# Attention context computed transposed from divided probabilities, on one core

**Profile.** The page is one execution under the profiler, slowest core; times in us unless marked ns, Lnnn a source line. Parts: engine busy times, 40 slices in busy tenths (PEclk is TensorE's granted clock), DMA queues, the critical chain, the costliest instruction groups (busy, mean ns, idle before and its releaser), DMA issues. The chain is left out here.

```text
span 2985.8 us, 63193 instructions
## 1 busy us (share of the span) xinstructions
PE 2844.6 (95%) x21971; PEld 2737.2 (92%) x21971; DVE 1851.6 (62%) x3027; ACT 1509.4 (51%) x3989; POOL 1498.7 (50%) x1492
## 2 busy tenths in 40 slices
PE   5999999999999999999999948997999999999996
PEld 4999999999999999999999938997999999999993
DVE  3566566666656566565656535664677777777764
ACT  4555555455454545545455425665545545445540
POOL 4344443544435354443445434552677767777760
PEclk8999999999999999999999969998999999999999
DMA  4001010110101001010100134553666766666799
GB/s 147 19 27 47 26 47 25 35 39 26 47 26 47 25 32 42 26 47 26 47 25 28 35 106 116 150 149 94 207 210 204 213 213 204 207 213 204 253 316 343
DMA packets 276738, 320.70 MB, mean 107 GB/s; under 512 B 17304, under 2 KB 275608, under 8 KB 276504
## 3 DMA queue, kind: packets, MB, share of 16 engines
q1 hardware_dynamic: 267320, 307.17, 33.1%
q10 hardware_dynamic: 9344, 12.59, 1.1%
HBM read 260.97 MB, written 58.72 MB: 107 GB/s over the span
## 5 line engine op out<-in xcount | busy, mean ns | idle before, releaser
L1672 PE MATMUL u_bank<-x_in,x_w 128*128 128x256 f32 x4608 | 574.1, 283 | 5.7 <-DVE x_w L1766 5.7
L1672 PEld LDWEIGHTS u_bank<-x_in,x_w 128*128 128x128 f32 x4608 | 569.2, 192 | 5.8 <-issue 5.8
L1034 POOL TENSOR_TENSOR hT_lo<-h_tmp,hT_hi 128x512 fp32r<-128x512 f32 x192 | 251.8, 1312 | 432.5 <-DVE hT_hi L883 431.3
L1835 POOL TENSOR_TENSOR x_aT<-x_act,x_aT 128x512 fp32r<-128x512 f32 x128 | 299.4, 2339 | 182.0 <-ACT x_aT L1743 182.0
L365 PE MATMUL m_bank<-yT_hi,w_hi 128*128 128x256 f32 x1152 | 340.9, 296 | 0.7
L1734 ACT ACTIVATE x_gelu<-u_bank,x_b1T 128x256 f32<-128x256 f32 x256 | 121.9, 476 | 409.7 <-PE u_bank L1672 409.7
L1831 POOL TENSOR_TENSOR x_w<-expert_raw,x_w 128x768 fp32r<-128x768 f32 x128 | 274.0, 2141 | 104.0 <-DVE x_w L1774 104.0
L365 PE MATMUL m_bank<-yT_hi,w_lo 128*128 128x256 f32 x1152 | 322.8, 280 | 0.0
L365 PE MATMUL m_bank<-yT_lo,w_hi 128*128 128x256 f32 x1152 | 322.7, 280 | 0.0
L1684 PE MATMUL o_bank<-x_w,x_aT 128*128 128x384 f32 x1536 | 287.8, 335 | 1.8 <-POOL x_aT L1835 1.8
L1766 DVE TENSOR_TENSOR x_w<-expert_raw,x_w 128x1536 fp32r<-128x1536 f32 x128 | 225.7, 1764 | 99.5 <-ACT x_w L1717 99.5
(11 more groups left out here) (217 smaller groups left out, 6892.4 us busy)
## 6 DMA issues: line engine op xcount, KB each, us to landing
expert_raw<-in_L_ffn_w_dram SPq DMA_DIRECT2D x384, 384.0 KB, 4.7
ws_raw<-in_L_ffn_w_slot_dram SPq DMA_DIRECT2D x32, 576.0 KB, 6.7
x_in<-in_x_dram SPq DMA_DIRECT2D x32, 384.0 KB
x_res<-in_x_dram SPq DMA_DIRECT2D x32, 384.0 KB, 4.1
residual<-f_sb SPq DMA_DIRECT2D x32, 384.0 KB, 2.5
yn<-yn_sb SPq DMA_DIRECT2D x32, 384.0 KB, 2.5
expert_out<-x_o SPq DMA_DIRECT2D x64, 192.0 KB, 3.0
slots2T<-residual SPq DMA_DIRECT2D x8, 1536.0 KB, 12.3
```

The source lines that it names most:

```text
L1034: nc.gpsimd.tensor_tensor(hT[i % 3][1][:], h_tmp[i % 2][:], hT[i % 3][0][:].bitcast(F32), ALU.subtract).then_inc(hl.sem, 1)
L1672: mm = pe.matmul(u_bank[n % BANKS][:, g, :], w1s[i % 2][a][:, c, g, c2 * P:(c2 + 1) * P], xT[e % 2][b][:, c, :], start=c == 0 and j == 0, ...
L1835: nc.gpsimd.tensor_tensor(aTs[i % 2][1][:], aT[i % 2][:], aTs[i % 2][0][:].bitcast(F32), ALU.subtract).then_inc(al.sem, 1)
```

**Timings so far.**

| what | before |
|---|---|
| median of 3 runs | 2988.2 us (2985.51 to 2989.6) |
| the profiled execution, its time | 2987.66 us |
| its span | 2985.8 us |
| PE busy | 2844.6 us (95%) |
| PEld busy | 2737.2 us (92%) |
| DVE busy | 1851.6 us (62%) |
| ACT busy | 1509.4 us (51%) |
| POOL busy | 1498.7 us (50%) |
| mean granted TensorE clock | 0.98 |

**Reference program.**

```python
q, k, v = split_heads(x @ wq + bq), split_heads(x @ wk + bk), split_heads(x @ wv + bv)
scores = jnp.einsum('bhqd,bhkd->bhqk', q, k) * scaling
scores = scores + attn_bias[:, None, :, :]
attn = jax.nn.softmax(scores, axis=-1)
ctx = jnp.einsum('bhij,bhjd->bhid', attn, v)
ctx = ctx.transpose(0, 2, 1, 3).reshape(b, n, d)
attn_out = ctx @ wo + bo
x = _rmsnorm(x + attn_out, alpha1, gamma1)
ff = jax.nn.silu(x @ w1 + b1) @ w2 + b2
```

**Patch.** Probabilities are multiplied with the reciprocal of their row sum on VectorE before TensorE transposes them. The context is then computed with the values as stationary operand, 32 columns of each head, four heads on the four column groups of one PSUM bank; the remaining 16 columns of each head sit zero-padded in 32-column blocks (`v_ends`) and two heads share one 32-partition block by accumulation. The result is already transposed, so the division at the copy and the transposition of the context go; the output projection's weight rows are loaded in the matching order. The order of the pieces on the engines is changed with it, and the scores of the second tile are taken on VectorE by halves, with divisions between.

```diff
-    ctx_sb = t_sb("ctx_sb", [P, D])
-    cT = [t_sb("cT_hi", [P, DC, P], F32R), t_sb("cT_lo", [P, DC, P], F32R)]
+    v_ends = t_sb("v_ends", [P, GT, 2, H // 2, HG])
+    cT = [[t_sb(f"cT_hi{t}", [P, DC, P], F32R), t_sb(f"cT_lo{t}", [P, DC, P], F32R)] for t in range(GT)]
...
+    def load_context_rows(eng):
+
+        by_head = wo.rearrange("(h e) f -> e h f", e=DH)
+        rows = stage[WO][:].rearrange("p (c f) -> p c f", c=DC)
+        for m in range(H // 2):
+            h = head(0, m)
+            eng.dma_start(rows[HG * m:HG * m + HG, 0:2, :], by_head[0:HG, h:h + 3:2, :]).then_inc(staged[WO].sem, 16)
+            for a in range(2):
+                last = HG * m + (DH - HG) * a
+                eng.dma_start(rows[last:last + DH - HG, 2, :], by_head[HG:DH, head(a, m), :]).then_inc(staged[WO].sem, 16)
...
-    U_PT, U_CTX, U_CT, U_WO, U_YT = ((8, 9), (11, 12)), (10, 14), (13, 16), (15, 17), (18, 19)
-    A_BANK = [a_bank[i] for i in (0, 1, 2, 0, 1, 2)] + [None, None] + [a_bank[i] for i in (0, 1, 2, 0, 1, 2, 0, 1, 2, 0, 2, 1)]
-    ZT_BANK = [a_bank[1], a_bank[0]]
+    U_PT, U_CTX, U_WO, U_YT = ((8, 9), (11, 12)), (10, 14), (13, 15), (16, 17)
+    A_BANK = [a_bank[i] for i in (0, 1, 2, 0, 1, 2)] + [None, None] + [a_bank[i] for i in (0, 1, 2, 0, 1, 2, 0, 1, 2, 0)]
+    ZT_BANK = [a_bank[0], a_bank[1]]
...
             def prob_T(g, t):
                 for par in range(2):
-                    pe.wait_ge(p_ok.sem, p_ok.at(g, 8 * t + 4 * (par + 1)))
+                    pe.wait_ge(pn_ok.sem, pn_ok.at(g, 2 * t + par + 1))
                     held, k = ((sc_ok, 3), (sc_ok, 3), (pt_ok, 1), (pt_ok, 2))[2 * t + par]
                     pe.wait_ge(held.sem, held.at(g, k))
                     bank = A_BANK[U_PT[t][par]]
...
             def context(g, t):
-                pe.wait_ge(v_ok.sem, v_ok.at(g, t + 1))
                 held, k = ((sc_ok, 4), (pt_ok, 3))[t]
                 pe.wait_ge(held.sem, held.at(g, k))
                 bank = A_BANK[U_CTX[t]]
                 for par in range(2):
                     pe.wait_ge(pt_ok.sem, pt_ok.at(g, 2 * t + par + 1))
                     for m in range(H // 2):
-                        h = head(par, m)
-                        mm = pe.matmul(bank[:, h * DH:(h + 1) * DH], pT[:, par, m, :],
-                                       v_sb[:, t, h * DH:(h + 1) * DH], start=True, stop=True)
-                mm.then_inc(a_full.sem, 1)
-
-            def context_T(g, t):
-                pe.wait_ge(ctx_ok.sem, ctx_ok.at(g, t + 1))
-                if t:
-                    pe.wait_ge(cl.sem, cl.at(g, 1))
-                bank = A_BANK[U_CT[t]]
-                for c in range(DC):
-                    mm = pe.transpose(bank[:, tok(c)], ctx_sb[:, tok(c)], ident[:])
+                        h = head(par, m) * DH
+                        pe.matmul(bank[HG * m:HG * m + HG, tok(par)], v_sb[:, t, h:h + HG], pT[:, par, m, :],
+                                  start=True, stop=True)
+                for a in range(2):
+                    for m in range(H // 2):
+                        mm = pe.matmul(bank[HG * m:HG * m + HG, tok(2)], v_ends[:, t, a, m, :], pT[:, a, m, :],
+                                       start=a == 0, stop=a == 1)
                 mm.then_inc(a_full.sem, 1)
 
             def project_out(g, t):
                 pe.wait_ge(cl.sem, cl.at(g, t + 1))
-                held, k = ((pt_ok, 4), (ctx_ok, 2))[t]
-                pe.wait_ge(held.sem, held.at(g, k))
+                if t:
+                    pe.wait_ge(pt_ok.sem, pt_ok.at(g, 4))
                 if first(g) and t == 0:
                     weight_ready(WO)
                 bank = A_BANK[U_WO[t]]
-                split_mm(bank[:, 0:D], [[cT[s][:, c, :] for s in range(2)] for c in range(DC)],
+                split_mm(bank[:, 0:D], [[cT[t][s][:, c, :] for s in range(2)] for c in range(DC)],
                          [[wo_s[s][:, c, :] for s in range(2)] for c in range(DC)]).then_inc(a_full.sem, 1)
...
-                if A: context_T(a, 0); context(a, 1); project_out(a, 0); context_T(a, 1)
+                if A: project_out(a, 0); context(a, 1)
...
-                act.wait_ge(a_full.sem, a_full.at(g, U_PT[t][0] + 1))
-                if t:
-                    act.wait_ge(ctx_ok.sem, ctx_ok.at(g, t))
-                else:
-                    if past(g, 1):
-                        act.wait_ge(ctx_ok.sem, ctx_ok.at(g - 1, 2))
...
                 if A: exps(a, 0, 0); exps(a, 0, 1); exps(a, 1, 0); prob_T(a, 0)
                 if R: xnT_step(r, 0)
                 if A: exps(a, 1, 1)
-                if R: xnT_step(r, 1); logits(r)
+                if R: xnT_step(r, 1)
+                if A: hi_cT(a, 0)
+                if R: logits(r)
                 if A: prob_T(a, 1)
-                if A: hi_T(a, 0, U_CT, cT[0][:], ch)
                 if R: comb_exp(r); disp_exp(r)
                 if M: silu(m, 2); silu(m, 3)
-                if A: hi_T(a, 1, U_CT, cT[0][:], ch)
+                if A: hi_cT(a, 1)
...
+                bank = A_BANK[U_V[t]][:, 0:D]
+                nc.vector.tensor_tensor(v_sb[:, t, :], bank, rows["bv"][:], ALU.add).then_inc(v_ok.sem, 1)
+                ends = [x.rearrange("p (b a c e) -> p a c b e", b=2, a=2, e=DH)[:, :, :, :, HG:DH] for x in (bank, rows["bv"][:])]
+                for a in range(2):
+                    at = (DH - HG) * a
+                    nc.vector.tensor_tensor(v_ends[:, t, a, :, at:at + DH - HG].rearrange("p (c b) e -> p c b e", b=2),
+                                            ends[0][:, a], ends[1][:, a], ALU.add).then_inc(v_ok.sem, 1)
+
+            def scores(g, t, half=None):
                 if t == 0:
                     dve.wait_ge(adj_landed.sem, adj_landed.at(g, 16))
                 dve.wait_ge(a_full.sem, a_full.at(g, U_S[1] + 1))
-                for par in range(2):
+                for par in (0, 1) if half is None else (half,):
...
-            def recips(g, t):
-                dve.wait_ge(p_ok.sem, p_ok.at(g, 8 * (t + 1)))
-                nc.vector.reciprocal(rsum[:, t, :], ssum[:, t, :]).then_inc(rs_ok.sem, 1)
-
-            def context(g, t):
-                dve.wait_ge(a_full.sem, a_full.at(g, U_CTX[t] + 1))
-                dve.wait_ge(rs_ok.sem, rs_ok.at(g, t + 1))
-                if t:
-                    dve.wait_ge(a_full.sem, a_full.at(g, U_CT[0] + 1))
-                else:
-                    if past(g, 1):
-                        dve.wait_ge(a_full.sem, a_full.at(g - 1, U_CT[1] + 1))
-                nc.vector.tensor_tensor(
-                    ctx_sb[:].rearrange("p (m a e) -> p m a e", m=2, e=DH),
-                    A_BANK[U_CTX[t]][:, 0:D].rearrange("p (m a e) -> p m a e", m=2, e=DH),
-                    rsum[:, t, :].rearrange("p (a m) -> p m a", m=2).unsqueeze(3).broadcast_to([P, 2, H // 2, DH]),
-                    ALU.mult).then_inc(ctx_ok.sem, 1)
+            def norms(g, t, par):
+                dve.wait_ge(p_ok.sem, p_ok.at(g, 8 * t + 4 * (par + 1)))
+                hs = slice(par * (H // 2), (par + 1) * (H // 2))
+                nc.vector.reciprocal(rsum[:, t, hs], ssum[:, t, hs]).then_inc(rs_ok.sem, 1)
+                dve.wait_ge(rs_ok.sem, rs_ok.at(g, 2 * t + par + 1))
+                nc.vector.tensor_tensor(s_sb[t][:, par, :, :], s_sb[t][:, par, :, :],
+                                        rsum[:, t, hs].unsqueeze(2).broadcast_to([P, H // 2, P]), ALU.mult
+                                        ).then_inc(pn_ok.sem, 1)
...
-                if A: scores(a, 0); scores(a, 1); recips(a, 0)
+                if A: scores(a, 0); norms(a, 0, 0); scores(a, 1, 0); norms(a, 0, 1); scores(a, 1, 1); norms(a, 1, 0)
                 if first(n): head_masks()
                 if N: norm_stats(n, x_landed, 16, x_in, st, mv, stats, meanvar)
                 if first(n): weight_lo(WV)
-                if A: context(a, 0); recips(a, 1)
-                if R: row_max(r); slot_max(r)
-                if A: lo_T(a, 0, U_CT, cT[0][:], cT[1][:], ch, cl)
-                if R: comb_norm(r); disp_recip(r)
-                if A: context(a, 1); residual(a, 0)
+                if A: norms(a, 1, 1); lo_T(a, 0, U_CTX, cT[0][0][:], cT[0][1][:], ch, cl)
+                if R: row_max(r); slot_max(r); comb_norm(r); disp_recip(r)
+                if A: residual(a, 0)
                 if M: h_hi(m, 2)
-                if A: lo_T(a, 1, U_CT, cT[0][:], cT[1][:], ch, cl)
+                if A: lo_T(a, 1, U_CTX, cT[1][0][:], cT[1][1][:], ch, cl)
                 if M: h_hi(m, 3)
```

More of the change, by code:

```diff
@@ L239, in setup_and_layer @@
     masks_ok, bias_ok, rows_ok = S("masks_ok", 6), S("bias_ok", 2), S("rows_ok", 2)
-    consts, phi_ok, phi_T = S("consts", 5), S("phi", 5), S("phi_T", 1)
+    consts, phi_ok, phi_T = S("consts", 6), S("phi", 5), S("phi_T", 1)
     def first(g):
@@ L263, in setup_and_layer @@
     zh, zl = S("zT_hi", 2), S("zT_lo", 2)
-    q_ok, k_ok, v_ok = S("q", 4), S("k", 3), S("v", 2)
```

(35 more changed lines are left out.)

**Predicted.** TensorE was taken to bound the layer: 2.3 us saved less 2.5 us of waits loses about 0.2 us a group, 6 us in all, with some 10 us more for slightly worse overlap: 2998 us, between 2950 and 3070 us.

**After the run.** The kernel now needs 0.75% more time.

The changed kernel took 3008.9 us (median of 4, 3007.9 to 3010.2) against 2987.8 us (median of 4): ratio 1.0075, 95% interval 1.0061 to 1.0089, slower by 21 us, a small difference but clear of the spread of the runs. Over the 32 groups of the layer that is 0.66 us a group. The stages behind the layer did not move: in the 1200 us from 1700 of before PE was busy for 1122.3 us, in the 1200 us from 1720 of after for 1123.3 us.

A forecast was written before the change was run, and what follows sets the result against it.

The forecast's parts named there:

- TensorE's saving: In each layer group, context products and context transpositions give way to 64 overlapping records: TensorE gains 2.7 us, nearer 2.3 us.
- The wait ahead of the first tile's transpositions: VectorE's division, behind another half's add and maximum, readies the second half late: TensorE idles 1.5 us a group.
- The second wait: At the second tile's context parts, 0.6 us of slack: ScalarE's order comes later, TensorE waits about 1 us more a group.
- TensorE bounds the kernel, so its own work counts: In the layer TensorE hardly idles, so its work and uncovered waits count: 2.3 less 2.5 us, about 0.2 us lost a group.
- A little worse overlap would cost 10 us more: In the context products, column groups overlapping a little worse than assumed would add some 10 us to the kernel.
- VectorE's extra work, about 3 us a group, fits otherwise: Apart from the delayed chain, VectorE's added work of about 3 us a group fits into its idle time.

**Why the prediction was right, and where it was off.**

The prediction was 2998 us, slower, in a range from 2950 to 3070 us; measured were 3008.9 us, 21 us slower than the 2987.8 us of before. The direction and both places of loss were right in outline. Its picture of what bounds the kernel was not, one reason fell, and the loss was twice the 10 us forecast.

**The main cause.** The division of the probabilities was put between the exponentials and TensorE's transposition, where there was no slack, and lengthened the chain that sets the time of a group. From the start of the scores to the piece behind the first tile's transpositions TensorE took 9.05 us instead of 7.32 us. The two stretches behind it got shorter: from there to the transposition of the second tile's probabilities, 5.37 us instead of 5.95 us, and from that to the fifth pair's feed-forward product, 5.39 us instead of 5.90 us. With the division left out altogether the changed kernel took 2960.9 us, 48 us less; with nothing but the division moved ahead in the old kernel it took 3042.9 us, 55 us more than before.

**TensorE's saving (predicted 2.3 us a group).** As work it was right: 2.2 us. The context on four column groups takes 1.01 us for 32 records, 0.032 us each, which is about what the scores take on four row groups (64 records in 1.99 us). The plain transpositions of the same streamed width take 0.87 us for 8 records, 0.11 us each, 3.4 times as much as one of these records. The Trainium skill (TensorE: Matmul & The Clock Gate, Part 3: Packing small matmuls — row/col tiling) gives 2.38 times for three column tiles of 512 streamed columns. By that most of the factor of four is due here too, and the trace agrees with its 3.4.

**The wait ahead of the first tile's transpositions (predicted 1.5 us).** Right in place and cause, small by 0.2 us: the stretch grew by 1.73 us. The forecast of when the second half is divided was right, 8.30 us after the start of the scores. What it left out is that TensorE starts 0.06 us after that, and that the four transpositions behind the stop then take 0.69 us (733.90 to 734.59) where the eight of before took 1.00 us in one run, 0.5 us for four. TensorE also stops ahead of the first half, 0.35 us, for the bank that VectorE's delayed add of the second tile frees; that stop lies before the longer one and adds nothing to it.

**The second wait (predicted 1 us, at the second tile's output projection, for its input parts).** It came, 0.94 us, but at another piece: the fifth pair's feed-forward product waits for ScalarE's SiLU to free its bank, just ahead of that projection, and no wait for the projection's own input shows. The prediction saw 0.6 us of slack at the projection and took it for the tightest place. The feed-forward product had none: its weight load already waited 0.26 us for the SiLU in the old kernel. That ScalarE's row would come later and not earlier was right: the SiLUs begin 18.92 us after the start of the scores instead of 18.28 us, and these 0.64 us are what a group loses.

**TensorE bounds the kernel, so its own work counts (predicted 2.3 less 2.5 us, a loss of 0.2 us a group; measured 0.64 us over the three stretches).** This is the step that failed. The saving and the waits were set side by side as terms, but up to the feed-forward product ScalarE decides, in the old kernel as in the new one: there PE starts 0.89 us after the SiLUs begin in both. TensorE saved 1.5 us between the second tile's transposition and that product, and none of it came through. The stretch did get 0.51 us shorter (5.90 to 5.39 us), but because ScalarE reaches its SiLUs 4.50 us after that transposition instead of 5.01 us: the cast of the first tile's context, 0.37 us, was moved out of this part of its row, and its copy of the probabilities starts 0.13 us sooner. The stretch was 5.39 us without the division as well, and 5.38 us with each group's second context product, 0.9 us, computed twice in it. The 0.7 us saved ahead of that transposition came through at 0.58 us. So the account is 1.73 us lost to the division, less 0.58 us of TensorE's saving, less 0.51 us of ScalarE's shorter row: 0.64 us. Computed twice, the second tile's context product cost 3.5 us in all and the first tile's, ahead of that transposition, 30.6 us. The Trainium skill (TensorEngine Tiling (Array Packing), PSUM Bottleneck) says that tiling makes TensorE faster but not the copies out of PSUM. The trace agrees in so far as the row that TensorE waits for is ScalarE's, with two such copies, and with exponentials, a table load and the SiLUs beside them.

**A little worse overlap would cost 10 us more.** This was the prediction's reason for going beyond its sum, and it fell: the overlap was nearly full, and for the second product a slower one would have cost next to nothing, as 0.9 us more in its place cost 0.1 us.

**VectorE's extra work, about 3 us a group, fits otherwise.** It is 72 us in all, 2.25 us a group, and the view shows no other wait of PE's matmuls for VectorE. But where it stands matters. VectorE first did the add and maximum of the other tile with the exponentials of the second half already done; with that swapped the kernel took 2996.1 us.

**How much was luck.** The direction hung on a difference of 0.2 us between two sums, less than the 0.23 us by which the first wait alone was missed. The saving was put about 1.7 us too high against what came through, the waits at 2.5 us where the stretches grew by 1.73 us, and ScalarE's shorter row was not in the sum; that these left the sign standing is partly luck.

What stays open. Without the division the three stretches give 23 us less than before, and 27 us were measured. From one group's scores to the next it is 52.98 us instead of 52.47 us (median of 13 groups of each kernel's trace), which is 16 of the 21 us; where the other 5 us arise was not looked for. That the 0.51 us is ScalarE's is read from the traces, and no run put the cast back alone. Whether a ScalarE order that frees the bank sooner would let the rest of TensorE's saving through was not tried.

**What to carry to other kernels.**

When an engine at 95% gets less to do, ask at each of its next waits how much slack there was, and look at its weight loads too: here the view of the matmuls listed no wait at all, while the weight load of one piece waited 0.26 us for ScalarE in every group, and what was saved ahead of it on TensorE alone was returned there. When such a stretch gets shorter all the same, check which engine's row got shorter before crediting the saving. An operation moved from behind a product to ahead of it may be small and still cost more than its length: reciprocal and product of a half took 0.89 us and lengthened the stretch by 1.73 us, as they landed behind the last exponential and behind another tile's work. Order the engine so that such an operation is next at hand when its input comes. To learn whether TensorE's time counts in a place, compute the same piece twice there: where the time hardly moves, as with the second tile's product, TensorE is not what the kernel waits for there.

**What the runs showed of the hardware.**

Four column groups overlap about as fully as four row groups: 32 records of 128 x 32 float32 weights with 128 streamed columns in 1.01 us, against 64 records in 1.99 us for the scores. Entering and leaving this form costs a little. From the start of the three transpositions ahead of it to the context's start the changed kernel has 0.42 us (737.09 to 737.51), where the old one, with no column groups, has 0.35 us (721.59 to 721.94). At the other end the last 16 records take 0.55 us where transpositions follow (743.31 to 743.86, with the second product computed twice), and 0.44 us where the same product follows once more (742.44 to 742.88), so the 32 records without the leaving are 0.90 us. The Trainium skill (TensorEngine Tiling (Array Packing), Key Properties) says that a change of tiling mode drains TensorE. By that a small gap is due at each change, and the trace agrees with 0.07 us on entering and 0.11 us on leaving.

The clock did not suffer from the new gaps: with three stops of 0.35 to 0.94 us in each group the granted clock of the 1200 us from 200 on stayed at 1.00, the 2.4 GHz level, as before.
